# A four-part transformer block on one core: wide q/k bias, folded v bias, context transposes moved out of the first stage

## The chip, the cores and the metric

The kernel runs on one core of one Trainium2 chip. The metric is the device time of one execution in microseconds; lower is better. The engines are TensorE (PE, matmuls; PEld is its weight load), VectorE (DVE), ScalarE (ACT), GpSimd (POOL) and SyncE (SP, which only issues transfers). Each engine works through its own list of instructions in order and waits for others by semaphores (`wait_ge`, `then_inc`).

## What is computed

There are 32 sequences of 64 tokens with 128 features, x, and a context of the same shape. Cut to what matters:

```python
x = x + L0_xattn(layernorm(x), ctx, ctx)   # autocorrelation "attention"
x = x + L0_ffn(layernorm(x))               # 8 experts, 2 per token
x = x + L1_xattn(layernorm(x), ctx, ctx)   # softmax attention with a mask
x = x + L1_ffn(layernorm(x))               # 8 chosen adapters, summed

# L0_xattn
q, k, v = queries @ Wq + bq, keys @ Wk + bk, values @ Wv + bv
corr = irfft(rfft(q) * conj(rfft(k)))      # over the 64 positions, per feature
weights, delay = top_k(corr, 4)
w = softmax(weights)
agg = sum(w[i] * roll(v, -delay[i]) for i in range(4))
out = agg @ Wo + bo
```

The four weights of one feature sum to one, so a constant added to v (its bias) comes out of the aggregation unchanged.

## The kernel before

The 2048 tokens are 16 tiles of 128 (two sequences each). A group is two tiles (PER), so there are eight groups (GROUPS).

**First stage.** Each engine runs a function `step(j, k)` per group; a group passes through it in up to five lags, so at one time an engine works on different parts of several groups. `sweep` calls it: the first lag + 1 steps are written out, the middle ones run in a hardware loop (`Fori`), the last ones are written out again. The steps 5 to 7 are looped on TensorE and VectorE, 5 and 6 on ScalarE, 4 to 6 on GpSimd; the same helper also drives TensorE and ScalarE in the last stage, with its own lag of 5.

What a group goes through, in order: ScalarE normalises x to xh (L580). GpSimd copies two context tiles to ctx_g (L480). TensorE transposes the context (L793), which ScalarE evicts to kT_all for the third part of the block (L615), and takes the Fourier transform of xh and context (L810, L811), which ScalarE evicts to xcf_g (L598). TensorE projects to q, v and k (L847, L852), each 128-column result followed by a narrow matmul that adds the bias at the zero frequency from bias3 (L848, L853). ScalarE evicts q and v in three pieces each (L628 to L636). VectorE multiplies the spectra of q and k (L1172); TensorE transforms back to the correlation (L819, L820), which ScalarE evicts (L604). VectorE takes the maxima (L1135), subtracts (L1138), marks the chosen delays (L1147) and, after ScalarE's exponential (L612), forms the weights (L1164). The weights are transposed (L802) and transformed (L834), multiplied with v's spectrum on VectorE (L1154), transformed back (L827, L828), scaled by VectorE to agg_g (L1126) and multiplied with Wo, again with a bias matmul (L783, L785). VectorE adds x (L1177) and takes statistics; GpSimd forms rstd from the variance (L499); VectorE normalises to xh2 (L1116); TensorE transposes it (L773) and makes the router's logits (L863).

The biases are loaded to three rows of biasf and split by VectorE (`split_biases`, L1082) into bfloat16 parts: the first half (v, k, q) ahead of the stage, the second half (output bias, two of the last stage) in step 1.

**Loads and gathers.** SP issues the loads in one queue (L414 to L440). GpSimd issues nine indirect gathers for the adapters in its steps 0 to 2 (L505, L509), behind the context copy of the step; it waits there for indices that VectorE computes (a_idx, L1103) from four small loads.

**Second stage.** VectorE routes the tokens (L1206 to L1289). Beside it TensorE and ScalarE make keys and values of the third part, `keys_values(0)` to `(8)` (L881, L654), from kT_all. TensorE's order is fixed: three groups, then the counting matmuls for the router (L905, L906), three groups, the 32 table matmuls (L919), the last groups. Then GpSimd gathers the experts' rows (L530), and the eight experts run. The last stage gathers the experts' results (L541) and runs the third and fourth part.

Of the kernel before, what the change touches and what calls it, by code (L numbers as in the profile page):

```python
# [17 lines left out]
BF16 = mybir.dt.bfloat16  # L18
# [76 lines left out]
def build(nc, x, ctx, mask, Wq0, bq0, Wk0, bk0, Wv0, bv0, Wo0, bo0, wg, w1, b1, w2, b2,  # L95
          Wq1, bq1, Wk1, bk1, Wv1, bv1, Wo1, bo1, g0, beta0, WA, bA, ids, weights, consts, out):
    es = ExitStack()
    with es:
# [40 lines left out]
        biasf = sb("biasf", [P, 6 * D])  # L139
        bhi = sb("bhi", [P, 6 * D], BF16)  # L140
        bmid = sb("bmid", [P, 6 * D], BF16)
        bres = sb("bres", [P, 6 * D])
        bias3 = sb("bias3", [P, 6 * D], BF16)
# [15 lines left out]
        ctx_g = sb("ctx_g", [P, PER, D])  # L159
# [75 lines left out]
        b_sel = sb("b_sel", [P, D])  # L235
        a_idx = sb("a_idx", [P, PICKS], I32)
# [60 lines left out]
        s_ctx_copied = sem("s_ctx_copied")  # L297
# [114 lines left out]
        def _(sp):  # L412
# [8 lines left out]
            sp.dma_start(ctx_all[:, 4:16], cv[:, 4:16]).then_inc(s_ctx_in1, 16)  # L421
            sp.dma_start(ids_b[:], ids.partition_broadcast(P)).then_inc(s_ad_in, 16)  # L422
# [41 lines left out]
        def _(pool):  # L464
# [4 lines left out]
            for i, b in ((3, bo0), (4, bo1), (5, beta0)):  # L469
                pool.dma_start(biasf[0:65:32, i * D:(i + 1) * D], b.partition_broadcast(3)).then_inc(s_b1_in, 16)  # L470
# [6 lines left out]
            def copy_ctx(j):  # L477
                if isinstance(j, int) and j in (0, 2):
                    pool.wait_ge(s_ctx_in0 if j == 0 else s_ctx_in1, 16)
                pool.tensor_copy(ctx_g[:], tiles(ctx_all, j)).then_inc(s_ctx_copied, 1)  # L480

# [6 lines left out]
            copy_ctx(0)  # L488
            deviation(1)

            def step(j, k):
                if k < LAST:
                    pool.wait_ge(s_dft, j + 1)
                    copy_ctx(j + 1)
                if k == 1:
                    deviation(2)
                if on(k, 3):
                    pool.wait_ge(s_var2, j - 2)
                    pool.tensor_tensor(rstd2[:], ve2[:], neghalf[:, 0:PER], ALU.pow).then_inc(s_rstd2_ok, 1)  # L499
                if isinstance(k, int) and k < 3:  # L500

                    if k == 0:
# [5 lines left out]
                    for i in range(3 * k, min(3 * k + 3, PICKS)):  # L508
# [5 lines left out]
            sweep(pool, step, 3, LAST)  # L514
# [55 lines left out]
        def _(act):  # L570
# [3 lines left out]
            for i, b in ((0, bv0), (1, bk0), (2, bq0)):  # L574
# [13 lines left out]
            def step(j, k):  # L588
# [24 lines left out]
                if on(k, 0):  # L613
                    act.wait_ge(s_ctxT, j + 1)
# [819 lines left out]
```

## Time and profile before

| what | us |
|---|---|
| three runs: median | 260.72 |
| three runs: lowest, highest | 259.1, 260.87 |
| profiled execution: span, first to last instruction | 256.1 |
| busy in the span: PE, DVE, ACT, POOL | 197.2, 139.7, 118.7, 111.0 |
| mean granted TensorE clock (1 is full) | 0.879 |

The profile gives the span of the profiled execution; the device time of that execution beyond its span is not recorded, so the runs' median stands beside it. Busy time is the sum of an engine's instructions; issuing transfers, semaphores and branches do not count. The first stage, from the first instruction to the router's first reduction, takes 82.5 us of the span; the routing and gathering until the first expert's transposes lasts to 112.7; the experts run to 176.4; the rest is the last stage.

### The profile page before, as it was taken

The numbers are of one execution on the slowest core, as the hardware profiler recorded it, in microseconds if no ns is written. First come the engines' busy times: TensorE is split into PE (matmuls) and PEld (weight loads), VectorE is DVE, ScalarE is ACT, GpSimd is POOL, SyncE is SP. The second block draws the span as 40 slices with busy tenths as digits, with TensorE's granted clock in tenths as the row PEclk, the third lists the DMA queues.
The fourth block names the chain that finished last, engine by engine and source line by source line (L and its number), as shares of the span: only waits on it lengthen the run. The fifth ranks groups of instructions, "written<-read, shape, count | busy, mean of one in ns | idle before, by whom it ended". The sixth has DMA issues, their size and how long they took to land.

```text
span 256.1 us, 4381 instructions
## 1 busy us (share of the span) xinstructions
PE 197.2 (77%) x1177; PEld 151.3 (59%) x1177; DVE 139.7 (55%) x602; ACT 118.7 (46%) x297; POOL 111.0 (43%) x129
## 2 busy tenths in 40 slices
PE   7668799999785983849999999995004585789873
PEld 2468699888564862734677776675002363566652
DVE  3687688887974788780111011111044578898760
ACT  2566787775312351334333455433002444688742
POOL 7168411011121029787655442000678788842320
PEclk9997999999996597576999999999655559999999
DMA  7869960000001000011312222111111111210011
GB/s 226 240 170 333 303 234 24 20 20 20 20 22 44 0 3 3 20 42 45 95 46 72 72 72 72 41 41 41 34 56 44 51 44 41 63 41 22 23 42 41
DMA packets 19547, 18.21 MB, mean 71 GB/s; under 512 B 2444, under 2 KB 15946, under 8 KB 19402
## 3 DMA queue, kind: packets, MB, share of 16 engines
q1 hardware_dynamic: 17080, 13.27, 17.2%
q0 software_dynamic: 2432, 4.73, 6.5%
q8 instruction: 7, 0.11, 0.2%
q14 instruction: 10, 0.08, 0.1%
q10 hardware_dynamic: 18, 0.00, 0.0%
HBM read 13.81 MB, written 4.19 MB: 70 GB/s over the span
## 4 chain that ended last, share of the span: by engine, by line
PE 35%; issue 23%; POOL 20%; DVE 7%; DMA 4%; SPq 4%; ACT 3%; DVEq 2%; POOLq 0%; ACTq 0%
PE bank L941 12%; PE bank L951 11%; POOL y_all L541 8%; POOL h_g L518 3%; POOL rstd L556 2%; PE bank L932 2%; POOL xr_g L530 2%; PE bank L1026 1%; DMA xr_g<-expert_rows_in,row_of 1%; PE bank L979 1%; SPq L422 1%; PE bank L996 1%; POOL rstd L499 1%; POOL a_rows L509 1%; ACT xh_g L702 1%
## 5 line engine op out<-in xcount | busy, mean ns | idle before, releaser
L541 POOL DMA_INDIRECT y_all<-expert_rows_out,from_slot x32 | 30.8, 963 | 33.2 <-DMA expert_rows_out<-y_g 24.5
L530 POOL DMA_INDIRECT xr_g<-expert_rows_in,row_of x32 | 33.4, 1045 | 19.3 <-PE bank L932 9.9
L685 ACT ACTIVATE h_g<-bank,cols 128x512 f32<-128x512 f32 x32 | 22.0, 688 | 33.6 <-PE bank L941 33.6
L941 PE MATMUL bank<-xrT_g,w_g 128*128 128x512 f32 x64 | 31.1, 632 | 0.9 <-ACT xrT_g L678 0.9
L951 PE MATMUL bank<-w_all,h_g 128*128 (+1 forms) x256 | 29.9, 275 | 0.0
L951 PEld LDWEIGHTS bank<-w_all,h_g 128*128 128x128 f32 x256 | 29.3, 192 | 0.5 <-issue 0.5
L499 POOL TENSOR_TENSOR rstd<-ve,cst 128x2 f32<-128x2 f32 x8 | 5.6, 699 | 42.2 <-DVE ve L1195 42.2
L1328 DVE TENSOR_TENSOR y_g<-bank,b_b 128x512 f32<-128x512 f32 x8 | 5.5, 692 | 31.7 <-PE bank L951 31.7
L702 ACT ACTIVATE xh_g<-x_all,nmr,rstd 128x128 f32<-128x128 f32 (+1 forms) x32 | 13.5, 482 | 19.4 <-DVE nmr L1367 19.4
L941 PEld LDWEIGHTS bank<-xrT_g,w_g 128*128 128x128 f32 x64 | 12.4, 205 | 14.1 <-issue 13.9
L556 POOL TENSOR_TENSOR rstd<-ve,cst 128x2 f32<-128x2 f32 (+2 forms) x12 | 12.4, 1034 | 17.4 <-DVE ve L1404 17.3
L1013 PE MATMUL bank<-cst,xh_g 128*128 128x128 f32 x16 | 3.9, 337 | 19.6 <-ACT xh_g L702 19.6
L1296 DVE COPY w_g<-w_all 128x512 f32 (+1 forms) x8 | 3.4, 426 | 21.8 <-PE bank L941 21.8
L518 POOL TENSOR_SCALAR h_g<-count,place 128x128 bf16<-128x128 bf16 x11 | 8.6, 799 | 15.1 <-DVE place L1267 15.1
L1346 DVE SCALAR_TENSOR_TENSOR x_all<-y_all,gate,x_all 128x128 f32<-128x128 f32 x16 | 5.6, 357 | 16.4 <-DMA y_all<-expert_rows_out,from_slot 16.3
L1013 PEld LDWEIGHTS bank<-cst,xh_g 128*128 128x128 f32 x16 | 2.2, 168 | 20.3 <-issue 18.3
L658 ACT ACTIVATE vw_all<-bank 128x256 f32<-128x256 f32 x8 | 3.1, 384 | 16.7 <-PE bank L897 16.7
L580 ACT ACTIVATE xh_g<-x_all,nmr,rstd 128x128 f32<-128x128 f32 (+1 forms) x16 | 6.9, 483 | 4.8 <-DVE nmr L1076 4.8
L895 PEld LDWEIGHTS bank<-wo,vT_g 128*128 128x128 f32 x32 | 6.7, 243 | 4.1 <-ACT vT_g L665 3.2
L895 PE MATMUL bank<-wo,vT_g 128*128 128x128 f32 x32 | 7.7, 355 | 1.8 <-ACT vT_g L665 1.8
L509 POOL DMA_INDIRECT a_rows<-in_L_ffn_W,a_idx x8 | 8.0, 1006 | 2.2 <-issue 2.2
L979 PE MATMUL bank<-kT_all,qT_g 128*128 128x128 f32 (+1 forms) x32 | 7.1, 355 | 2.5 <-ACT qT_g L742 2.4
(219 smaller groups left out, 527.9 us busy)
## 6 DMA issues: line engine op xcount, KB each, us to landing
w_all<-in_L_ffn_w SPq DMA_DIRECT2D x1, 2048.0 KB, 11.4
expert_rows_out<-y_g SPq DMA_DIRECT2D x8, 256.0 KB, 2.6
mask_i<-in_mask_Bx1xS_ik SPq DMA_DIRECT2D x1, 1024.0 KB, 7.9
expert_rows_in<-xh_g SPq DMA_DIRECT2D x8, 128.0 KB, 1.8
out<-fin_g SPq DMA_DIRECT2D x8, 128.0 KB, 1.8
ctx_all<-in_ctx SPq DMA_DIRECT2D x1, 768.0 KB, 7.4
cst<-in_constants SPq DMA_DIRECT2D x1, 576.0 KB, 4.2
x_all<-in_x SPq DMA_DIRECT2D x2, 256.0 KB, 3.5
```

The lines of the kernel that those rows point to most:

```text
L499: pool.tensor_tensor(rstd2[:], ve2[:], neghalf[:, 0:PER], ALU.pow).then_inc(s_rstd2_ok, 1)
L509: pool.indirect_dma_start(out=a_rows[:, i, :], out_offset=None, in_=WA.rearrange("a o d -> (a o) d"), in_offset=bass.IndirectOffsetOnAxis( ...
L518: last = pool.tensor_scalar(hot_place[:, i, :], count16[:], place[:, i // TILES, i % TILES:i % TILES + 1], None, ALU.is_equal)
L530: pool.indirect_dma_start(out=xr_g[:, e % 2, c, :], out_offset=None, in_=xbuf, in_offset=bass.IndirectOffsetOnAxis(ap=row_of[:, e * SC + c ...
L541: pool.indirect_dma_start(out=y_all[:, t, k, :], out_offset=None, in_=ybuf, in_offset=bass.IndirectOffsetOnAxis(ap=from_slot[:, k, t:t + 1 ...
L556: pool.tensor_tensor(rstd3[:].rearrange("p n t -> p (n t)")[:, cols], ve3[:, cols], neghalf[:, cols], ALU.pow).then_inc(s_rstd3_ok, 1)
L685: act.activation(h_g[:, c, :], bank[1 + c][:, :], ACT.Gelu, bias=cols35[:, bass.ds(HC * e + c, 1)]).then_inc(s_gelu, 1)
L702: last = act.activation(dst[:, t, :], src[:, bass.ds(PER * g + t, 1), :].rearrange("p a d -> p (a d)"), ACT.Identity, bias=nmr3[:, n, t:t ...
L895: pe.matmul(o, vT_g[:, j % 2, t * P:(t + 1) * P], wo1[:], start=True, stop=False)
L941: pe.matmul(bank[1 + c][:, :], w1_g[:, c * P:(c + 1) * P], xrT_g[:], start=True, stop=True).then_inc(s_f1, 1)
L951: last = pe.matmul(bank[6][:, s * D:(s + 1) * D], h_g[:, c, s * P:(s + 1) * P], w2_all[:, bass.ds(e, 1), c, :].rearrange("p a d -> p (a d) ...
L979: last = pe.matmul(bank[7][:, t * P:(t + 1) * P], qT_g[:, t * P:(t + 1) * P], kT_all[:, bass.ds(PER * (j - 2) + t, 1), :].rearrange("p a d ...
```

## The change

- The q and k bias are added by one wide matmul of 512 columns (two biases, each repeated for two tiles), issued ahead of the four projections that then accumulate on it, in one bank. The v projection stands alone in another bank, without bias, behind a wait for ScalarE's v eviction, and ScalarE waits for it (s_proj) after the q eviction.
- bv Wo + bo is formed once: SP loads bo to all partitions (vo_b) and bv as a column (bv0_c), VectorE repeats the column (bvo_rep), TensorE multiplies it with Wo ahead of its first step, VectorE adds bo. GpSimd adds the result to x, two tiles a step, and VectorE's addition of x waits for that (s_xb). The bias matmul behind Wo goes.
- bias3 holds four biases in place of six.
- GpSimd's copies of the context go; TensorE reads ctx_all. The context transposes and their evictions move from the first stage's steps into `keys_values`, one group ahead, through banks 0 and 1.
- `sweep` writes out all steps, on all engines, in the first and in the last stage.
- The adapter gathers move from GpSimd's steps 0 to 2 to its steps 3 to 5, behind the rstd of the step.

```diff
-        def sweep(eng, step, lag, last=GROUPS):
-            for j in range(lag + 1):
-                step(j, j)
-            with eng.Fori(lag + 1, last) as j:
-                step(j, lag + 1)
-            for j in range(last, GROUPS + lag):
+        def sweep(step, lag):
+            for j in range(GROUPS + lag):
                 step(j, j)
...
             sp.dma_start(ctx_all[:, 4:16], cv[:, 4:16]).then_inc(s_ctx_in1, 16)
+            sp.dma_start(vo_b[:], bo0.partition_broadcast(P)).then_inc(s_bv0_in, 16)
+            sp.dma_start(bv0_c[:], bv0.unsqueeze(1)).then_inc(s_bv0_in, 16)
             sp.dma_start(ids_b[:], ids.partition_broadcast(P)).then_inc(s_ad_in, 16)
...
 # GpSimd
             deviation(0)
-            copy_ctx(0)
             deviation(1)
             def step(j, k):
-                if k < LAST:
-                    pool.wait_ge(s_dft, j + 1)
-                    copy_ctx(j + 1)
                 if k == 1:
                     deviation(2)
+                if k < GROUPS:
+                    pool.wait_ge(s_xh, j + 1)
+                    if k == 0:
+                        pool.wait_ge(s_vo_ev, 1)
+                    pool.tensor_tensor(tiles(x_all, j), tiles(x_all, j),
+                                       vo_b[:].unsqueeze(1).to_broadcast([P, PER, D]), ALU.add).then_inc(s_xb, 1)
                 if on(k, 3):
                     pool.wait_ge(s_var2, j - 2)
                     pool.tensor_tensor(rstd2[:], ve2[:], neghalf[:, 0:PER], ALU.pow).then_inc(s_rstd2_ok, 1)
-                if isinstance(k, int) and k < 3:
+                if 3 <= k < 6:
...
 # TensorE, projections of a step
+                    pe.matmul(bank[2][:, :].rearrange("p (n t d) -> p n t d", n=2, t=PER), at_dc[:],
+                              bias3[:, 0:2 * D].rearrange("p (n d) -> p n d", n=2).unsqueeze(2).to_broadcast(
+                                  [P, 2, PER, D]), start=True, stop=False, skip_group_check=True)
+                    for n, w in ((0, wq0[:]), (1, wv0k0[:, D:2 * D])):
+                        for t in range(PER):
+                            last = pe.matmul(bank[2][:, (PER * n + t) * D:(PER * n + t + 1) * D], xcf_g[:, n, t, :], w,
+                                             start=False, stop=True, skip_group_check=True)
+                    last.then_inc(s_qv, 1)
+                    if k > 0:
                         pe.wait_ge(s_v_ev, j)
-                    for n, spec, w, part in ((0, 0, wq0[:], 2), (1, 1, wv0k0[:, 0:D], 0)):
...
+                    for t in range(PER):
+                        last = pe.matmul(bank[1][:, t * D:(t + 1) * D], xcf_g[:, 1, t, :], wv0k0[:, 0:D],
+                                         start=True, stop=True)
                     last.then_inc(s_proj, 1)
...
-            sweep(pe, step, 4)
+            pe.wait_ge(s_bv0_rep, 1)
+            pe.matmul(bank[5][:, GC:GC + D], bvo_rep[:], wo0[:], start=True, stop=True).then_inc(s_vo, 1)
+            sweep(step, 4)
...
 # TensorE, second stage
+            def turn_ctx(j):
+                if j == 1:
+                    pe.wait_ge(s_cT_ev, 1)
+                if j > 1:
+                    pe.wait_ge(s_ctxT_ev, j - 1)
+                for t in range(PER):
+                    last = pe.transpose(bank[1 - j % 2][:, t * P:(t + 1) * P], ctx_all[:, PER * j + t, :], ident)
+                last.then_inc(s_ctxT, 1)
+            turn_ctx(0)
             def keys_values(k):
+                if k < LAST:
+                    turn_ctx(k + 1)
                 if k < GROUPS:
                     kv = bank[2 + 3 * (k % 2)]
+                    pe.wait_ge(s_ctxT_ev, k + 1)
...
 # VectorE
             v.wait_ge(s_pset, 7)
-            v.wait_ge(s_b0_in, 48)
+            v.wait_ge(s_b0_in, 32)
             split_biases(0)
+            v.wait_ge(s_c_in, 16)
+            v.wait_ge(s_bv0_in, 32)
+            v.tensor_scalar(bvo_rep[:], ident, 0.0, bv0_c[:], ALU.mult, ALU.add).then_inc(s_bv0_rep, 1)
             statistics(1)
-            v.wait_ge(s_c_in, 16)
+            v.wait_ge(s_vo, 1)
+            v.tensor_tensor(vo_b[:], bank[5][:, GC:GC + D], vo_b[:], ALU.add).then_inc(s_vo_ev, 1)
             v.wait_ge(s_ad_in, 64)
```

ScalarE's `turned_ctx(j)` evicts one transposed group to kT_all; it is called once ahead of its `keys_values` and then one group ahead inside it, as on TensorE.

## Rows read from the trace of the kernel before

**Rows 1.** Busy us by stretch with count, then TensorE clock, DMA share, GB/s.

```profile
49.10:56.30 7.20, 7.03 (x63) 6.54 (x63) 5.82 (x29) 5.36 (x16) 1.05 (x2) 1.00 0.06 18
```

**Rows 2.** Waits of the first 60 us: total us, times, longest.

```profile
DVE xh_g L1116 <- POOL rstd L499: 3.8, 4, 1.1
...
PE bank L793 <- POOL ctx_g L480: 3.1, 2, 2.3
```

**Rows 3.** Order of time, POOL and DVE: start us, duration us, idle before.

```profile
37.12 0.71 POOL L499 TENSOR_TENSOR rstd<-ve,cst 128x2 f32<-128x2 f32 x1 [6.62 <-DVE ve L1195]
...
37.87 0.67 DVE L1116 TENSOR_SCALAR xh_g<-x_all,mv,rstd 128x128 f32<-128x128 f32 x2 [0.76 <-POOL rstd L499]
...
63.52 0.68 DVE L1172 TENSOR_TENSOR qk_g<-q_g,bank 128x512 f32<-128x512 f32 x1
```

**Rows 4.** Order of time, the first 15 us.

```profile
1.68 5.40 PE L760 MATMUL bank<-ones 128*128 128x512 bf16 x13 [1.68 <-POOL ones L466]
...
6.55 3.28 SPq L422 DMA_DIRECT2D ids_b<-in_L_ffn_ids  x1
...
9.17 0.60 ACT L598 ACTIVATE xcf_g<-bank 128x512 f32<-128x512 f32 x1 [1.25 <-PE bank L811]
...
10.78 0.27 SPq L425 DMA_DIRECT2D w_c<-in_L_ffn_weights  x1
...
13.55 0.23 DVE L1103 TENSOR_SCALAR a_idx<-ids_b,cst 128x8 int32<-128x8 int32 x1 [1.55 <-DMA w_c<-in_L_ffn_weights]
...
14.16 0.67 DVE L1172 TENSOR_TENSOR qk_g<-q_g,bank 128x512 f32<-128x512 f32 x1
```

**Rows 5.** DMA issues: KB each, us from issue to landing.

```profile
ctx_all<-in_ctx SPq DMA_DIRECT2D x1, 768.0 KB, 7.4
```

**Rows 6.** Order of time on TensorE, 22 to 24 us.

```profile
22.02 0.64 PE L810 MATMUL bank<-cst,xh_g 128*128 128x128 f32 x2
...
23.71 0.39 PE L819 MATMUL bank<-cst,qk_g 128*128 128x128 f32 x2
...
23.93 0.39 PE L820 MATMUL bank<-cst,qk_g 128*128 128x128 f32 x2
```

**Rows 7.** Order of time, 18 to 26 us.

```profile
18.95 0.37 ACT L615 ACTIVATE kT_all<-bank 128x256 f32<-128x256 f32 x1
...
21.90 0.17 DVE L1076 SCALAR_TENSOR_TENSOR nmr<-mv,rstd 128x8 f32<-128x8 f32 x1 [0.75 <-POOL rstd L485]
21.99 0.35 DVE L1084 CAST bhi<-biasf 128x384 bf16<-128x384 f32 x1
...
24.69 0.35 DVE L1094 CAST bias<-bres 1x384 bf16<-1x384 f32 x1
...
25.88 0.40 POOL L480 COPY ctx_g<-ctx_all 128x256 f32<-128x256 f32 x1
25.92 0.66 DVE L1138 TENSOR_TENSOR diff_g<-corr_g,top 128x256 f32<-128x256 f32 x1
```

**Rows 8.** Granted TensorE clock in tenths, 40 slices of 6.4 us.

```profile
PEclk9997999999996597576999999999655559999999
```

**Rows 9.** Groups by line: busy us, mean ns, idle us before.

```profile
L509 POOL DMA_INDIRECT a_rows<-in_L_ffn_W,a_idx x8 | 8.0, 1006 | 2.2 <-issue 2.2
...
L848 PE MATMUL bank<-bias,at_dc 128*128 128x128 bf16 x28 | 6.1, 219 | 0.0
...
L1138 DVE TENSOR_TENSOR diff_g<-corr_g,top 128x256 f32<-128x256 f32 x8 | 3.6, 454 | 0.6
```

**Rows 10.** Order of time, second stage, TensorE and DVE.

```profile
82.41 1.22 PE L886 MATMUL bank<-kT_all,wk 128*128 128x256 f32 x2
...
89.49 0.28 PE L905 MATMUL bank<-hot,before 128*128 128x256 bf16 x1
...
90.55 0.68 DVE L1248 TENSOR_TENSOR_SCAN run_s<-cst,bank 128x256 f32<-128x256 f32 x1
...
112.73 1.08 PE L932 MATMUL bank<-cst,xr_g 128*128 128x128 f32 x4 [1.30 <-DMA xr_g<-expert_rows_in,row_of]
```

More of the change, by code:

```diff
@@ L235, in build @@
         b_sel = sb("b_sel", [P, D])
+        vo_b = sb("vo_b", [P, D])
+        bvo_rep = sb("bvo_rep", [P, P])
+        bv0_c = sb("bv0_c", [P, 1])
         a_idx = sb("a_idx", [P, PICKS], I32)
@@ L475, in _ @@
             pool.wait_ge(s_c_in, 16)
[L477 to L480, printed above, removed]
             def deviation(part):
@@ L507, in step @@
                                                 ).then_inc(s_abg, 16)
-                    for i in range(3 * k, min(3 * k + 3, PICKS)):
+                    for i in range(3 * (k - 3), min(3 * (k - 3) + 3, PICKS)):
                         pool.indirect_dma_start(out=a_rows[:, i, :], out_offset=None,
@@ L751, in _ @@
             act.activation(warm[:, 0:1], warm[:, 1:2], ACT.Exp)
-            sweep(act, step, 5)
+            sweep(step, 5)
         @block.tensor
@@ L778, in project @@
                         pe.wait_ge(s_agg, j - 2)
-                        if k == 3:
-                            pe.wait_ge(s_bset, 2)
                         for t in range(PER):
-                            o = bank[6][:, GC + t * D:GC + (t + 1) * D]
-                            pe.matmul(o, agg_g[:, 2 * t:2 * t + 2, :].rearrange("p s l -> p (s l)"), wo0[:],
-                                      start=True, stop=False)
-                            last = pe.matmul(o, at_all[:], bias3[:, 3 * D:4 * D], start=False, stop=True)
+                            last = pe.matmul(bank[6][:, GC + t * D:GC + (t + 1) * D],
+                                             agg_g[:, 2 * t:2 * t + 2, :].rearrange("p s l -> p (s l)"), wo0[:],
+                                             start=True, stop=True)
                         last.then_inc(s_outp, 1)
-                if on(k, 0):
-                    pe.wait_ge(s_ctx_copied, j + 1)
-                    if k > 0:
-                        pe.wait_ge(s_ctxT_ev, j)
-                    for t in range(PER):
-                        last = pe.transpose(bank[4][:, GC + t * P:GC + (t + 1) * P], ctx_g[:, t, :], ident)
-                    last.then_inc(s_ctxT, 1)
                 if on(k, 2):
                     pe.wait_ge(s_chosen, j - 1)
-                    if k == GROUPS:
-                        pe.wait_ge(s_ctxT_ev, GROUPS)
                     if k > 2:
@@ L810, in step @@
                         pe.matmul(bank[0][:, t * P:(t + 1) * P], xh_g[:, t, :], fwd, start=True, stop=True)
-                        last = pe.matmul(bank[0][:, GC + t * P:GC + (t + 1) * P], ctx_g[:, t, :], fwd,
+                        last = pe.matmul(bank[0][:, GC + t * P:GC + (t + 1) * P], ctx_all[:, PER * j + t, :], fwd,
                                          start=True, stop=True)
@@ L895, in keys_values @@
                         pe.matmul(o, vT_g[:, j % 2, t * P:(t + 1) * P], wo1[:], start=True, stop=False)
-                        last = pe.matmul(o, at_all[:], bias3[:, 4 * D:5 * D], start=False, stop=True)
+                        last = pe.matmul(o, at_all[:], bias3[:, 2 * D:3 * D], start=False, stop=True)
                     last.then_inc(s_vw, 1)
@@ L1042, in _ @@
             pe.wait_ge(s_masked, 1)
-            sweep(pe, step, 5)
+            sweep(step, 5)
         @block.vector
@@ L1082, in split_biases @@
             def split_biases(half):
-                cols = slice(3 * D * half, 3 * D * (half + 1))
+                cols = slice(2 * D * half, 2 * D * (half + 1))
                 v.tensor_copy(bhi[:, cols], biasf[:, cols])
@@ L1197, in step @@
                     v.reciprocal(rs_all[:, bass.ds(j - 1, 1), :], ssum[:])
-            sweep(v, step, 4)
+            sweep(step, 4)
             def whole(ap):
```

62 lines of the change are left out of this document (32 added, 30 removed).

## The prediction

> **What bounds the kernel now.** I read first the busy time by stretch. In a settled step of the first stage TensorE (PE) is busy 7.03 us of 7.20, VectorE (DVE) 5.82, ScalarE (ACT) 5.36, GpSimd (POOL) 1.05 [rows 1]: PE looks like the bound, and most of the change takes work from PE. The waits correct this. DVE stands still once in each settled step, for POOL's rstd: four waits, 3.8 us together [rows 2]. Each DVE step ends by sending a variance to POOL and the next begins with what comes back, so DVE's work plus that round trip is a closed ring, and its period is what the steps show; PE's queue merely fills nearly as much. In order of time, the one unrolled step of this kind has 0.76 us of idle there, of which POOL's rstd takes 0.71 [rows 3]; the three looped ones have 1.0 each ((3.8 - 0.76)/3). The ring holds nothing of PE.
>
> Then the queue of input loads and the first 15 us: SP's issue of ids_b, next behind the last context load, takes 3.28 us, and DVE does not get w_c, the fourth small load behind it, before 13.55 [rows 4]. The context load lands 7.4 us after its issue at 5.62, at 13.0 [rows 5]. PE's warm-up ends at 7.08, and the first qk product runs at 14.16 [rows 4], the eighth at 63.52 [rows 3]. I use these two as the stage's milestones.
>
> **Start of the stage: a new wait.** Two loads (vo_b, bv0_c) now stand behind the context load, ahead of ids_b. DVE waits for both before bvo_rep, and PE waits for bvo_rep before its first step. Queued behind that DVE wait are statistics(1) and the adapter's small operations; behind PE's wait, all of the stage. SP's later loads move by two issues and hide. The landing is bounded by the context's, 13.0, and by w_c's, 13.55: I take 13.3. Were the loads not held up by the context at all, they would be there some 3 us after SP is free at 9.83 (w_c: issued 10.78, seen 13.55, so 2.8 [rows 4]): 12.6, the lower end.
>
> From there: bvo_rep 0.25 (the a_idx operation took 0.23); the 128-column vo matmul 0.2 to 0.4; four Fourier matmuls at 0.22 start to start [rows 6], 0.9; to ACT's end of xcf 0.7, with its 0.60 [rows 4]; one wide bias matmul of 512 columns and four f32 matmuls, 1.1; then three q evictions, each about the 0.37 of the context eviction [rows 7], with the hand-over 1.4. That puts qk at 17.9 at the full clock. But PE will have been idle from 7.08 to 13.5. After an idle of 2.3 us [rows 2] a pair of matmuls took 0.64 us, and 0.39 from 23.71 on [rows 6]; the granted clock had fallen to the lower of its levels, 1.2 GHz, and came back to 2.4 (the slice of 19 to 26 us shows 7 tenths [rows 8]). At the lower level PE's part of 2.2 doubles and qk comes at 20.1. I take the Fourier matmuls slow and half of the projections, 19.4: **+5.2 us** at the first milestone (bounds +3.7 and +6.0, or +3.0 with the early landing).
>
> **Given back over the steps.** (a) The context eviction, 0.37 of ACT between exp and the q evictions [rows 7], leaves the path to the second qk, where DVE's softmax product is then the limit: -0.3. (b) The gathers leave POOL's steps 0 to 2. There POOL delivered the last rstd late and DVE waited 0.75 [rows 7]; now that wait is gone, -0.75. What is late next is nothing of POOL: the ring of DVE. PE's 2.3 us wait for ctx_g vanishes too [rows 2], but DVE was busy beside it, so it counts zero. (c) The second half of the bias splitting, 21.99 to 25.04 in seven operations on 384 columns [rows 7], now covers 256: -0.7. It lies on DVE's path in that step. (d) Unrolling: three of the four rstd waits fall from about 1.0 to 0.76 (3.8 less four times 0.76 [rows 2, 3]): -0.75.
>
> (e) PE loses two transposes a step, and eight bias matmuls of 0.22 busy time [rows 9] shrink to one wide one. At most 2 us of PE time a step, and **zero** on the path: the ring covers it, about 7.0 us without loop cost. If that cover is not there, see the first rival. The v bias costs DVE nothing per step, the x and bias addition goes to POOL.
>
> (f) POOL's eight additions of 256 columns: a copy of as many took 0.40 [rows 7]; two inputs at most twice that, 0.8. POOL has over 6 us idle ahead of each rstd [rows 3], so they hide, except in steps 3 to 5 where the gathers now stand behind the rstd: step 3 issues four of 1.0 with 0.3 idle between [rows 9], 5.2 in all, plus 0.8 and the rstd's 0.71, 6.7 of a 7.0 us period. They still fit. Beside DVE they can hurt: diff_g took 0.66 while the POOL copy ran [rows 7], where the other seven averaged 0.42 ((3.6 - 0.66)/7 [rows 9]). I take half of such a hit in most steps, **+0.4** (0 to 2).
> The Trainium skill (SBUF — State Buffer, section "SBUF: two separate sides") says that VectorE operations with two SBUF inputs and GpSimd operations exclude each other for a whole instruction. The row's 0.24 agrees in sign and is less than the copy's 0.40. Taken whole, that rule of the Trainium skill would give the sum of the third rival. By the same skill's GPSIMD Engine Reference (section 3.1, 2.6 cycles an element) the addition is an estimated 0.56 us.
>
> Step sum to the eighth qk: 5.2 - 0.3 - 0.75 - 0.7 - 0.75 + 0.4 = +3.1. The drain of the stage saves two narrow bias matmuls ahead of the last x1, but DVE is busy with its normalisation until nearly then: -0.1.
>
> **The second stage pays for the moved transposes.** PE runs here at the lower clock for long (5 to 7 tenths in six of the seven slices from 77 to 122 us [rows 8]). Before: PE starts the key and value matmuls at 82.41, three groups later counts at 89.49, and DVE takes the counts up at 90.55 [rows 10]; with 0.4 of counting the slack is 0.6. Now four groups of two transposes stand ahead of the count. A pair starts 0.44 (full clock) to 0.88 later, so 1.8 to 3.5 us more PE work, less the slack: +1.2 to +2.9. ACT's eight evictions of 0.37 run between. PE's added work brings the return of the clock no later in the best case: I take **+1.4** (0 to 3). The groups before the table hide in PE's wait for the marks; the last transpose pair, 0.9, fits the 1.30 us that PE waits for xr_g [rows 10]. Loops unrolled in the last stage: 0 (-0.3 to 0), as POOL's gathers set its pace.
>
> **Sum:** +3.1 - 0.1 + 1.4 = +4.4 on the profiled span of 256.1, 260.5. The median of the runs, 260.72, lies 4.6 above that span; their spread is 1.8. I let the 4.6 stand: 265.1.
>
> **Rivals.**
> 1. *PE is the bound after all.* For it: 7.03 of 7.20 busy. Against: the DVE waits for POOL. Then the four settled periods fall from 7.0 to about 6.3 (7.2 less 0.44 of transposes, less eight bias matmuls at half their busy time, 0.9, plus 0.4 for the wide one): 2.8 less, 262.3.
> 2. *Not slower: the loads land early.* SP's 3.28 us stall could be the ring of descriptors, not the data; were vo_b and bv0_c in by 9.5, PE would start under 2 us late, and qk would be set by DVE's a_idx wait, shifted by two issues: +0.9 in place of +5.2, total 260.8. It decides at the landing: below 9.8 this rival, above 12.5 the forecast. Against it stands w_c's arrival behind the context.
> 3. *POOL's additions block DVE* in each of eight steps for their full 0.4 to 0.8, 3.2 to 6.4 us, not 0.4 in all: 268 to 271. For it the 0.66 of diff_g; against, the additions can mostly run beside DVE operations that read PSUM or one tile.
> The exclusion that the Trainium skill states (SBUF — State Buffer, the section named above) would give this result, and the one row bears it out in part.
> 4. *The change does more than it costs*: 1 and 2 together, with the transposes hidden behind the softmax: 265.1 - 2.8 - 4.3 - 1.4 = 256.6.
>
> **Chances.** Forecast 0.60, rivals 0.11, 0.13, 0.09 and 0.07. A change of 1%, 2.6 us, is about what the measurement can tell from none. The forecast's own range is 261.5 (full clock, transposes nearly hidden) to 268; its lower tenth counts as same. Slower: 0.54 + 0.09 + 0.03 of rival 1 = 0.66; same: 0.06 + 0.08 + 0.12 = 0.26; faster: 0.08. The range for 8 in 10 runs from 260.9, taking in half of rival 2 and all of 1, to 268.7.
>
> **What would show it.** PE's first Fourier matmul near 14 behind bvo_rep, with DVE waiting for bv0_c before; the first qk at 19 to 20; matmul pairs of 0.64 there. The settled period 7.0, with PE idle 0.7 or more in it, and DVE's wait for rstd 0.76 in each. POOL's rstd not later in steps 4 to 6. The count on PE over 1 us after hot is ready. The prediction is wrong if PE starts before 10, if the settled period falls clearly under 6.9, or if the count still waits for DVE.

## The result, and the profile after

The changed kernel takes 264.58 us (median of 4 runs, 263.56 to 265.44), the kernel before 259.91 on the same chip (4 runs, 258.32 to 260.87): ratio 1.0183, 95% interval [1.0125, 1.0242]. The forecast was 265.1 with a range of 260.9 to 268.7, and slower was the likeliest sign. The profiled execution has a span of 261.8 and lasted 263.56, so 1.8 us lie around the span. All ratios below are to the kernel before on the same chip. They leave out executions that were over 1.5% slower than the fastest of their kernel; the medians hold them.

The start of the stage, in order of time (start us, duration us, engine, line; in brackets the idle time before it and what ended it):

```profile
6.71 3.79 SPq L422 DMA_DIRECT2D vo_b<-in_L_xattn_bo  x1
...
10.54 0.43 SPq L423 DMA_DIRECT2D bv_c<-in_L_xattn_bv  x1
...
14.28 0.29 DVE L1112 TENSOR_SCALAR bvo_rep<-cst,bv_c 128x128 f32<-128x128 f32 x1 [4.42 <-DMA bv_c<-in_L_xattn_bv]
...
14.72 0.77 PE L864 MATMUL bank<-wo,bvo_rep 128*128 128x128 f32 x2 [8.01 <-DVE bvo_rep L1112]
15.28 0.63 PE L804 MATMUL bank<-cst,xh_g 128*128 128x128 f32 x2
...
18.28 1.06 PE L842 MATMUL bank<-wq,xcf_g 128*128 128x128 f32 x4
...
20.23 0.38 ACT L622 ACTIVATE q_g<-bank 128x256 f32<-128x256 f32 x1 [1.65 <-PE bank L842]
...
21.51 0.69 DVE L1187 TENSOR_TENSOR qk_g<-q_g,bank 128x512 f32<-128x512 f32 x1 [4.68 <-ACT q_g L624]
```

Read it from below. The first qk product comes at 21.51, 7.35 us after the one of before [rows 4]. It waits for q, q for the projections of q and k, whose two rows take 1.06 each (0.61 at the full clock), these for the Fourier pairs at 0.63 (0.39 at the full clock, [rows 6]). TensorE had been idle for 8.01 us, until bvo_rep, and bvo_rep waited 4.42 for bv0_c.

The same kernel by stretch (the columns are those of [rows 1]):

```profile
14.70:21.50 6.80, 6.09 (x27) 5.73 (x28) 1.98 (x14) 2.58 (x7) 1.71 (x2) 0.50 0.72 197
54.41:61.36 6.95, 6.30 (x51) 5.81 (x51) 5.79 (x30) 4.97 (x15) 4.15 (x5) 1.00 0.16 47
```

The granted clock is 0.50, the lower level of 1.2 GHz, through the whole first step. In a settled step TensorE has 6.30 us of work where it had 7.03 [rows 1], 12 matmuls fewer, and the step is 0.25 shorter, not 0.73.

Where the time went is told by the eight qk products, from which the table gives four, with the time from the eighth to the end of the span. The experiments that follow are in it too; each row is one execution.

| kernel | 1st | 2nd to 3rd | 4th to 8th | 8th | 8th to end |
|---|---|---|---|---|---|
| before | 14.16 | 8.11 | 28.65 | 63.52 | 192.6 |
| after | 21.51 | 6.50 | 28.36 | 68.69 | 193.1 |
| e1_loads_first | 15.09 | 8.02 | 28.36 | 63.78 | 192.7 |
| e2_warm | 18.45 | 8.02 | 28.37 | 67.16 | 192.8 |
| e3_pefill | 20.68 | 6.50 | 28.34 | 67.85 | 193.2 |
| e4_unroll (of before) | 14.99 | 6.87 | 27.80 | 62.54 | 192.7 |
| e5_fill | 15.64 | 6.51 | 28.36 | 62.83 | 193.1 |
| e6_ring | 15.35 | 6.33 | 26.84 | 61.06 | 193.2 |
| e7_turn | 17.54 | 6.33 | 28.35 | 64.81 | 193.0 |
| e8_all | 13.94 | 6.32 | 26.82 | 60.20 | 192.7 |
| e9_noadd | 16.86 | 7.29 | 27.87 | 64.34 | 192.0 |
| e10_gather | 16.23 | 8.13 | 29.39 | 66.16 | 192.7 |
| e11_best | 14.35 | 6.32 | 26.98 | 60.75 | 192.9 |
| e12_unroll_ring (of before) | 14.60 | 7.77 | 28.14 | 63.49 | 193.8 |

After against before: +7.35 at the first product, +5.45 at the third, +5.17 at the eighth, +5.7 at the end. Nearly all of the loss is there at the first product, a quarter of it is given back by the third, and some 0.5 is added behind the eighth. The size of the first loss varies: e3, whose first step is that of the changed kernel, has its first product at 20.68, 0.83 earlier, with an issue of vo_b of 2.38 in place of 3.79.

### The profile page after: what moved, and what is told of

Read it like the earlier page. It is cut to its first block, busy times and chain, and to the rows that moved or that the text cites. A ratio compares the mean times of both kernels' runs of the same rounds, so it can differ in the third digit from the quotient of the medians.

```text
span 261.8 us, 4139 instructions
## 1 busy us (share of the span) xinstructions
PE 192.9 (74%) x1123; PEld 147.3 (56%) x1123; DVE 138.7 (53%) x604; ACT 118.4 (45%) x297; POOL 112.5 (43%) x128
## 4 chain that ended last, share of the span: by engine, by line
PE 36%; issue 17%; POOL 15%; DVE 13%; DMA 5%; ACT 5%; DVEq 4%; SPq 4%; POOLq 0%; ACTq 0%
PE bank L952 12%; PE bank L962 11%; POOL y_all L539 7%; POOL h_g L516 3%; POOL rstd L554 2%; POOL rstd L498 2%; DVE picked L1162 2%; POOL xr_g L528 1%; SPq L422 1%; PE bank L943 1%; DVEq L1195 1%; DMA bv_c<-in_L_xattn_bv 1%; DMA y_all<-expert_rows_out,from_slot 1%; PE bank L990 1%; DMA xr_g<-expert_rows_in,row_of 1%
## 5 line engine op out<-in xcount | busy, mean ns | idle before, releaser
L952 PE MATMUL bank<-xrT_g,w_g 128*128 128x512 f32 x64 | 31.8, 643 | 0.9 <-ACT xrT_g L682 0.9
L706 ACT ACTIVATE xh_g<-x_all,nmr,rstd 128x128 f32<-128x128 f32 x32 | 13.5, 483 | 19.9 <-DVE nmr L1383 19.9
L482 POOL TENSOR_TENSOR rstd<-ve,cst 128x4 f32<-128x4 f32 (+1 forms) x3 | 3.7, 1234 | 18.3 <-DVE ve L1082 16.4
L596 ACT ACTIVATE xcf_g<-bank 128x512 f32<-128x512 f32 x8 | 4.8, 596 | 11.0 <-PE bank L805 11.0
L794 PE MATMUL bank<-cst,s_g 128*128 128x128 f32 x16 | 3.5, 300 | 8.5 <-DVE s_g L1179 8.5
L578 ACT ACTIVATE xh_g<-x_all,nmr,rstd 128x128 f32<-128x128 f32 x16 | 6.9, 482 | 4.9 <-DVE nmr L1087 4.9
L1007 PE MATMUL bank<-x_all,cst 128*128 128x256 f32 x16 | 5.5, 423 | 4.9 <-DVE nmr L1383 4.3
L1037 PE MATMUL bank<-xT_g,wq 128*128 128x256 f32 x16 | 7.2, 537 | 2.3 <-ACT xT_g L730 1.9
```

The source lines that it names most:

```text
L578: last = act.activation(xh_g[:, t, :], x_all[:, bass.ds(PER * j + t, 1), :].rearrange("p a d -> p (a d)"), ACT.Identity, bias=nmr1[:, bass ...
L706: last = act.activation(dst[:, t, :], src[:, bass.ds(PER * g + t, 1), :].rearrange("p a d -> p (a d)"), ACT.Identity, bias=nmr3[:, n, t:t ...
L952: pe.matmul(bank[1 + c][:, :], w1_g[:, c * P:(c + 1) * P], xrT_g[:], start=True, stop=True).then_inc(s_f1, 1)
L1037: pe.matmul(bank[2][:, 0:GC], wq1[:], xT3_g[:], start=True, stop=True).then_inc(s_qp, 1)
```

## The experiments

The theory at this point: the loss is TensorE and DVE waiting for two small loads that stand behind a 768 KB context load, made dearer by the clock that falls meanwhile; the settled steps cannot pay it back, since a ring of DVE and POOL sets their length. Rivals: TensorE sets the settled steps; POOL's additions; the transposes moved to the second stage.

**The loads, issued earlier** (code shortened, semaphores left out).

```
 sp.dma_start(dst, w)                       # the four first-layer weights
+sp.dma_start(vo_b[:], bo0.partition_broadcast(P))
+sp.dma_start(bv0_c[:], bv0.unsqueeze(1))
 sp.dma_start(x_all[:, 4:8], ...); sp.dma_start(x_all[:, 8:16], ...); sp.dma_start(ctx_all[:, 4:16], ...)
-sp.dma_start(vo_b[:], ...); sp.dma_start(bv0_c[:], ...)
```

> The kernel after with one edit: the loads of vo_b and bv0_c are issued right behind the four first-layer weights instead of behind the 768 KB context load. The broadcast vo_b still takes its 3.8 us to issue, so bv0_c is issued at about 8.4 instead of 10.54. Theory (the late landing of bv0_c holds DVE's bvo_rep, and with it TensorE's first matmul): bv0_c lands between 10.7 and 12.4, TensorE starts 2.3 to 3.5 us earlier than 14.72, the eighth q/k product comes earlier by as much (68.69 to about 65.2 to 66.4), and the time falls from 264.6 to about 261 to 262. Rival A (the landing is covered by other work; the loss is in the settled steps): the eighth product and the time stay within 0.5 us. Rival B (the clock's fall, not the wait, is the cost): TensorE starts earlier, but its pairs of the first step still take 0.63, and of the gain in the start less than half is left at the second product.

Measured: 258.23 us, ratio to before 0.9976 [0.9934, 1.0018]; the kernel after has 1.0183. Two DMA issues moved up give back 2.1%, some 5.4 us: the whole loss. The first product comes at 15.09, 6.4 earlier, more than the 2.3 to 3.5 of my theory. In order of time, the issuing queue and TensorE:

```profile
4.61 0.43 SPq L419 DMA_DIRECT2D vo_b<-in_L_xattn_bo  x1
...
7.21 2.56 SPq L424 DMA_DIRECT2D ids_b<-in_L_ffn_ids  x1
...
9.42 0.46 PE L864 MATMUL bank<-wo,bvo_rep 128*128 128x128 f32 x2 [3.59 <-DVE bvo_rep L1112]
...
11.86 1.06 PE L842 MATMUL bank<-wq,xcf_g 128*128 128x128 f32 x4
```

My expectation had vo_b's own issue as slow (3.8 us). It takes 0.43. The slow issue is that of whatever stands next behind the 768 KB: ids_b before (3.28, [rows 4]), vo_b after (3.79), ids_b again here (2.56). So bv0_c was in before DVE asked for it at 8.99. Rival A falls. Rival B is not borne out in this execution: the Fourier pairs take 0.39, only the projections 1.06, and of 6.42 gained at the first product, 6.43 stand at the second. That is one execution: in e7, e9 and e10, which keep the early loads, the pairs of the first step take 0.63 again and the first product comes at 16.23 to 17.54. And at the third product only 4.91 are left here (29.11 against 34.02). That asked for the next experiments.

**The clock alone.** `WARM_UP = 50` in place of 13, nothing else.

> The kernel after with 50 warm-up matmuls instead of 13, so that TensorE is busy until about 14.3, when bv0_c lands; no wait is changed. Theory: what the idle stretch of 8 us costs besides the wait itself is the lower granted clock of the first step (pairs of 0.63 instead of 0.39, projections 1.06 instead of 0.61); with the clock kept, the first q/k product comes 1.5 to 2.5 us earlier than 21.51 and the time falls by 1.5 to 2 us. Rival (the clock comes back in any case before it matters, the waits for the biases, ScalarE's normalisation and POOL's power set the step): first product within 0.5 us of 21.5, time the same.

Measured: 262.00, ratio 1.0140 [1.0064, 1.0217]. The first product came 3.06 earlier. bvo_rep began at 13.38 here (14.28 after), as SP's slow issue took 2.55 and not 3.79; the other 2.16 are the clock, 1.00 in the stretch of the first step where it was 0.50. That part came as expected. The time followed less than expected, and the two intervals overlap (the kernel after has 1.0183 [1.0125, 1.0242]): the third step takes 8.02 where after has 6.50, so 1.52 of the 2.16 are given back.

**Why the third step differs.** After, e1 and e2 have the same instructions in it. (Two extracts: first DVE in after, then DVE and TensorE in e1_loads_first.)

```profile
27.52 0.69 DVE L1187 TENSOR_TENSOR qk_g<-q_g,bank 128x512 f32<-128x512 f32 x1
...
30.76 0.61 DVE L1150 MAX8 top<-corr_g 128x8 f32<-128x64 f32 x4
```

```profile
21.09 0.69 DVE L1187 TENSOR_TENSOR qk_g<-q_g,bank 128x512 f32<-128x512 f32 x1
...
25.50 0.61 DVE L1150 MAX8 top<-corr_g 128x8 f32<-128x64 f32 x4 [1.09 <-ACT corr_g L602]
...
21.12 0.48 PE L794 MATMUL bank<-cst,s_g 128*128 128x128 f32 x2 [2.55 <-DVE s_g L1179]
...
22.26 0.64 PE L804 MATMUL bank<-cst,xh_g 128*128 128x128 f32 x2
```

From the second product to the maxima: 3.24 us after, 4.41 in e1, 4.78 before (20.46 to 25.24). DVE's own work is as short in e1 as in after; it then waits 1.09 for corr_g, since TensorE's pairs take 0.64 after an idle time of 2.55.

```
+if k == 2:
+    for t in range(11): pe.transpose(bank[4][:, GC + ...], ctx_all[:, t % 4, :], ident)   # read by nobody
 if on(k, 2): pe.wait_ge(s_chosen, j - 1)
```

> The kernel of the earlier loads (e1_loads_first) with 11 more transposes on TensorE, read by nobody, in one place: in the third step, where TensorE sat idle for 2.55 us until s_g. It tells why the third step takes 8.02 us in e1_loads_first (and 8.11 in the kernel before) and 6.50 in the kernel after, whose work is the same as e1's. Theory (the granted clock fell to the low level in the idle time: e1's pairs took 0.64 there, those of the kernel after 0.39): the pairs of the third step take 0.39, DVE's wait for corr_g (1.09) goes, the third period falls by 1.1 to 1.5 us, and the time by about as much (258.2 to 257). Rival (the third step is set by DVE's bias split and POOL's power, and the late start of the kernel after only hid these): period and time within 0.4 us of e1's.

```profile
21.65 0.69 DVE L1190 TENSOR_TENSOR qk_g<-q_g,bank 128x512 f32<-128x512 f32 x1
...
24.89 0.61 DVE L1153 MAX8 top<-corr_g 128x8 f32<-128x64 f32 x4
...
21.68 0.44 PE L797 MATMUL bank<-cst,s_g 128*128 128x128 f32 x2 [0.90 <-DVE s_g L1182]
...
22.40 0.39 PE L807 MATMUL bank<-cst,xh_g 128*128 128x128 f32 x2
```

The mechanism is confirmed in the trace: pairs of 0.39, no wait for corr_g, a third step of 6.51, and an eighth product 0.95 earlier than e1's although the first was 0.55 later. The time did not confirm it: 259.56, ratio 1.0033 [0.9994, 1.0071], against e1's 0.9976 [0.9934, 1.0018]. The profiled execution, 257.69, is the fastest of the ten. What the others lost isn't in any trace here, and stays open; that the filling hurts where the clock has already fallen is a guess.

After's own third step keeps the full clock without filling. Why is not shown. That the clock had already fallen once, in the first step, does not explain it, for in e10 it was low in the first step and fell in the third again:

```profile
10.00 0.64 PE L804 MATMUL bank<-cst,xh_g 128*128 128x128 f32 x2
...
22.16 0.44 PE L794 MATMUL bank<-cst,s_g 128*128 128x128 f32 x2 [2.44 <-DVE s_g L1179]
...
23.24 0.64 PE L804 MATMUL bank<-cst,xh_g 128*128 128x128 f32 x2
```

In e9 it is the same. Nor does the idle time ahead of the step tell: the clock fell with 2.28 before, 2.35 in e9 and 2.55 in e1, and stayed with 2.10 in after and 2.31 in e3.

**Is TensorE the bound of the settled steps?**

```
+if 3 <= k < GROUPS:
+    for t in range(3): pe.transpose(bank[4][:, GC + ...], ctx_all[:, t, :], ident)          # read by nobody
```

> The kernel after with three more transposes on TensorE (about 0.6 us, of a context tile into columns that nobody reads) at the start of each of the steps 3 to 7, where TensorE waits for s_g. It tells whether TensorE's removed matmuls could have shortened the settled steps. Theory (the ring of DVE and POOL sets the period of 7.0 us, and TensorE has 0.7 us to spare): the period stays within 0.1 of 7.0, TensorE's idle time before the transposes of s_g goes to about 0.1, and the time stays within 0.5 us. Rival (TensorE sets the period, its idle time being only pipeline gaps): each of five periods grows by 0.5 to 0.6, and the time by 2.5 to 3 us.

```profile
53.57:60.52 6.95, 6.68 (x54) 6.04 (x54) 5.79 (x29) 4.97 (x15) 4.15 (x5) 1.00 0.16 49
```

The settled step is 6.95 with 6.30 us of TensorE and 6.95 with 6.68; 263.30, ratio 1.0189 [1.0109, 1.0269], that of after. The rival falls. (The added work was 0.38 busy, not the 0.6 that I gave it.)

**The transposes back in the first stage**, on the kernel of the earlier loads: `turn_ctx` goes from the second stage into the step, with its eviction.

> The kernel of the earlier loads with the context transposes put back into the steps of the first stage (straight from the context tile, evicted by ScalarE where the kernel before had it), and none in the second stage. Theory (ring of DVE and POOL, TensorE with 0.7 us to spare; the second stage pays for them): the settled period stays at 7.0 to 7.1, the second stage's start gets 0.4 us shorter (what the kernel after lost there), the time 0 to 0.7 us shorter than e1's 258.2. Rival (taking them out of the steps is where the change gains): the period grows to 7.2, as in the kernel before, and the time by about 1 us.

```profile
50.53:57.48 6.95, 6.57 (x53) 5.93 (x53) 5.79 (x30) 5.24 (x16) 4.15 (x5) 1.00 0.16 47
```

258.26, ratio 0.9944 [0.9909, 0.9980] against e1's 0.9976; the intervals overlap. The settled step is the same 6.95, and from the eighth product to the end it takes 193.0, e1 192.7. Where the context is transposed makes no difference that these runs can show, in either stage. Its first step had the clock low (first product 17.54) and its third not (6.33), as in after, but here TensorE's idle time in the third step is broken by the transposes (1.32 and 0.34).

**Unrolling alone**, on the kernel before.

> The kernel before with one part of the change: the loops of the two sweeps are unrolled on every engine. Theory (as in the prediction's term for unrolling, about 0.75 us over the settled steps of the first stage, and next to nothing in the last): 0.3 to 1 us faster than the kernel before. Rival A: the branches of the loops lie beside other engines' work, no difference (within 0.3 us). Rival B: the longer instruction streams are fetched late and cost: slower by 0.5 to 3 us, spread over all stages.

```profile
48.69:55.64 6.95, 6.95 (x62) 6.55 (x62) 5.81 (x29) 5.35 (x16) 1.05 (x2) 1.00 0.08 21
```

258.35, ratio 0.9960 [0.9914, 1.0006], not to be told from none by the time. The trace is plainer: fourth to eighth product 27.80 in place of 28.65. The unrolled step is 6.95, and TensorE is busy in all of it: without loops, TensorE's work and the ring are equally long in the kernel before. Its third step is shorter too, 6.87 in place of 8.11, though the gathers, the context copy and the bias split are those of before:

```profile
21.56 0.69 DVE L1166 TENSOR_TENSOR qk_g<-q_g,bank 128x512 f32<-128x512 f32 x1 [0.51 <-issue]
22.16 0.16 DVE L1070 SCALAR_TENSOR_TENSOR nmr<-mv,rstd 128x8 f32<-128x8 f32 x1
...
25.34 0.61 DVE L1129 MAX8 top<-corr_g 128x8 f32<-128x64 f32 x4
```

The second product comes 1.10 later than before, and DVE then finds rstd there (nmr reads it, without a wait): POOL ends it at 21.90, and at 21.87 before, where DVE asked earlier and waited 0.75 [rows 7].

**POOL's additions and the gathers.** Without the additions (`s_xb` and its wait gone; the output then lacks the folded bias), and with the gathers back (`if k < 3` in place of `if 3 <= k < 6`), both on the kernel of the earlier loads:

> The kernel of the earlier loads (e1_loads_first) without POOL's eight additions of vo_b into the x tiles and without DVE's wait for them; the output lacks the folded bias (bo0 + bv0 Wo0). It measures the prediction's term for these additions. Theory (prediction's f, +0.4 us, by single collisions with DVE): the settled periods are those of the unrolled kernel before (7.00, 6.95, 6.95, 6.90) instead of 7.00, 7.07, 6.95, 7.33, and the eighth product comes 0.5 us earlier against the third one. Rival A (the additions lie beside DVE's work and the longer periods have another cause): the periods stay. Rival B (they hold DVE's port in every step): more than 1 us less.

> The kernel of the earlier loads with the adapter gathers back in POOL's steps 0 to 2, as in the kernel before. The prediction gave 0.75 us to moving them (term b: DVE waited 0.75 for POOL's rstd behind gathers and a context copy). Theory of the prediction: DVE waits 0.5 to 0.8 us for rstd of the third part again, second product to third 8.0 to 8.8 us. Theory formed since: the four gathers of step 0 end at about 19.6 and the power 1.65 later at about 21.2, just before DVE asks for it at 21.70, so that without the copy of 0.64 in front of it the gathers cost nothing here; and as TensorE's low clock sets the third step in e1 in any case, the third product moves by less than 0.3 us. Time within 0.7 us of e1's 258.2 in both.

Without the additions the four settled steps take 27.87, as in e4's 27.80, and 0.49 less than e1's 28.36; 257.62, ratio 0.9899 [0.9835, 0.9964], which overlaps e1's. (Its first product is late, 16.86, as TensorE ran the whole first step at the lower clock.) The last settled step of e1 shows the collision; under it the same operation of e9_noadd:

```profile
59.40 0.71 POOL L494 TENSOR_TENSOR x_all<-x_all,vo_b 128x256 f32<-128x256 f32 x1
...
59.44 1.01 DVE L1131 TENSOR_SCALAR xh_g<-x_all,mv,rstd 128x128 f32<-128x128 f32 x2 [0.75 <-POOL rstd L498]
```

```profile
60.30 0.60 DVE L1125 TENSOR_SCALAR xh_g<-x_all,mv,rstd 128x128 f32<-128x128 f32 x2 [0.75 <-POOL rstd L492]
```

Normalising xh2 takes 1.01 beside the addition and 0.60 without.

The gathers were a surprise: 261.55, ratio 1.0096 [1.0058, 1.0134]. DVE does not wait for the last rstd (POOL ends it at 22.44, DVE asks at 22.94), and the third step is 8.13 against 8.02, as my newer theory had it. But the settled steps take 7.44, 7.31, 7.33 and 7.31:

```profile
53.76 0.71 POOL L498 TENSOR_TENSOR rstd<-ve,cst 128x2 f32<-128x2 f32 x1 [5.91 <-DVE ve L1211]
54.44 0.73 POOL L494 TENSOR_TENSOR x_all<-x_all,vo_b 128x256 f32<-128x256 f32 x1
...
54.51 1.01 DVE L1131 TENSOR_SCALAR xh_g<-x_all,mv,rstd 128x128 f32<-128x128 f32 x2 [0.75 <-POOL rstd L498]
```

POOL's next addition is released with xh (ScalarE), and with nothing else to do POOL runs it at once behind rstd, just as DVE starts on xh2. In steps 3 to 5 of the changed kernel gathers stand between the two, and the addition comes some 2.5 us later (in e1 at 55.00, rstd being done at 52.45), beside operations of DVE that it hurts less. The move of the gathers helps in the settled steps, where the prediction saw nothing. The traces hold 1.03 of the 3.3 us between the two medians in these steps and 0.11 in the third; the first product's 1.14 lies behind bvo_rep (9.01, as in e1), in an execution whose clock was lower in that stretch, and what is left is not explained.

**Shortening the ring.** On the kernel of the earlier loads, order alone:

```
 DVE:  -normalise()  ahead of the maxima        +normalise()  behind max and diff
 PE:   -corr behind the DFT                     +corr ahead of it; turn_xh2() behind the q/k projections
 ACT:  corr_g evicted ahead of xcf_g, xT2_g behind the three evictions of q
```

> The kernel of the earlier loads with another order inside the steps: DVE normalises xh2 after the maxima and differences of the next group instead of ahead of them, so that POOL's power (rstd) runs beside DVE's maxima; to feed these, TensorE takes corr ahead of the DFT and ScalarE evicts it first; the transposes of xh2 go behind the q/k projections and their eviction behind those of q. No work is added or taken away. Theory (a ring of DVE's 6.25 us and POOL's 0.75 us sets the period of 7.0): the period falls to TensorE's 6.3 to 6.5, 0.5 to 0.7 us in each of five steps, the time by 2 to 3.5 us against e1's 258.2. Rival (some other wait, such as ScalarE's evictions of q or TensorE's transposes, is as late): the period stays at 6.9 to 7.0.

```profile
47.52:54.28 6.76, 6.21 (x51) 5.86 (x51) 5.85 (x28) 5.07 (x15) 4.56 (x6) 1.00 0.18 50
```

256.83, ratio 0.9886 [0.9790, 0.9981]. The settled step falls to 6.76, and DVE no longer waits for rstd. The four settled steps lose 0.47, 0.30, 0.20 and 0.55 against e1, less than the 0.5 to 0.7 that I expected; a new wait appeared. In the waits of the last three of them (total us, times, longest) TensorE stands for the evicted transposes of xh2:

```profile
PE bank L863 <- ACT xT_g L616: 1.7, 3, 0.6
```

> The kernel before with its sweeps unrolled (e4_unroll) and the same order inside the steps as in e6_ring, nothing else: TensorE keeps its separate bias matmuls and the context transposes. It tells what the matmuls that the change removes are worth where the ring of DVE and POOL is shorter. Theory (with the ring shortened TensorE's 7.0 us of work sets the period here, 6.2 in e6_ring): periods of 6.9 to 7.2, no better than e4_unroll's 6.95, so that the change's savings on TensorE were real and only stood behind the ring. Rival (the removed matmuls were hidden or pipelined work, worth nothing in any order): periods of 6.75 to 6.8 as in e6_ring.

```profile
49.19:56.34 7.15, 6.99 (x63) 6.63 (x60) 5.86 (x28) 5.38 (x16) 1.09 (x2) 1.00 0.07 21
```

259.75, ratio 0.9999 [0.9973, 1.0025]. The kernel before, unrolled, with the same order: 7.15 a step, TensorE busy 6.99 of it. So the matmuls that the change removes are worth 0.39 a step (7.15 - 6.76) once DVE no longer waits for rstd, and nothing before. The two kernels differ in POOL's additions and the context copies as well, which the difference holds too.

Two combinations, to beat both kernels:

> The earlier loads, 25 warm-up matmuls instead of 13 (TensorE busy until about 9.2, when bvo_rep is there), the gather indices computed after the first q/k product instead of ahead of it, the fill of e5_fill and the order of e6_ring together. Theory: first product 1 to 2 us earlier than e1's 15.09 (projections at the high clock), third period 1.1 to 1.5 shorter, settled periods 0.5 to 0.7 shorter: 252 to 255 us, ratio to the kernel before 0.972 to 0.985. Rival: the gains cover each other (what one step gains, the next waits for), no better than the best of e5_fill and e6_ring alone.

> The parts of e8_all without its fill, and in the order of e6_ring two more moves: TensorE turns xh2 between the q and the k projection instead of behind both, and ScalarE evicts it ahead of q instead of behind it. In e6_ring TensorE waited 0.56 us in every step for the eviction of xh2's transposes. Theory (that wait is what is left of the ring's gain, TensorE busy 6.2 of 6.77): periods of 6.3 to 6.5, eighth product at 58 to 59.3, time 254 to 256, ratio to the kernel before 0.977 to 0.987. Rival (q comes later by the eviction ahead of it, and the product with it): periods of 6.7 to 6.9 as in e6_ring.

e8_all: 256.19, ratio 0.9871 [0.9799, 0.9943]; e11_best: 256.10, 0.9883 [0.9821, 0.9946]. Both are faster than the kernel before by 1.2 to 1.3%, short of what I gave them, and not to be told from e6_ring or from each other. The first product came at 13.94 and 14.35, 1.15 and 0.74 before e1's; that much of the start was in e8's expectation. e11's second order took TensorE's wait for the eviction away and put another in its place, its rival: q comes later, the product with it, and the waits now show

```profile
PE bank L805 <- DVE qk_g L1187: 1.3, 3, 0.5
```

with steps of 6.73 to 6.78.

## Why the prediction held, and which of its steps did not

The time and the sign held, the time by luck in part. The start cost 2.15 more than forecast and the second stage 1.0 less. What the steps give back came out as forecast (-2.18 from the first product to the eighth, forecast -2.1), but most of it is a third step that held the full clock; in e1 the same steps give back 0.67. The span was 1.3 us longer than forecast (+5.7, not +4.4), and what lies around it 2.8 shorter (1.8, not the 4.6 between the median of the runs shown and the one profiled span), while the median lies 1.0 above the profiled run.

- **What bounds the settled steps**: right. DVE waits for rstd 0.74 to 0.76 in each, TensorE is idle 0.66 to 0.76, and neither 0.38 more work on it (e3) nor the transposes (e7) move the step. Rival 1 falls. In one point it was too simple: in the kernel before, without its loops, TensorE's work is as long as the ring (e4).
- **Start, +5.2**: the wait and its place were right, the term was mis-sized: +7.35 (+6.5 in e3, which has the same start), beyond its upper bound of +6.0. bvo_rep began at 14.28, not behind a landing of 13.3, and the lower clock lasted through all of the first step, not half of the projections. Rival 2 asked the right question, where the stall of SP comes from. In the kernel as changed the loads came at 14.1, and the rival falls. With the two loads ahead of the context load (e1) they are there in time, and the first product stands at +0.93, near the rival's +0.9, right behind DVE's a_idx, as it had it; whether the stall behind that load is one of data or of descriptors, no run shows.
- **(a) Context eviction, -0.3**: -0.29 (second product less first); with the eviction back in the step (e7) it is -0.01.
- **(b) and (c), rstd and bias split, -1.45**: second to third product 1.61 less. The sum looks right, the steps behind it were not. DVE's way to the maxima did get shorter by 1.54 (4.78 to 3.24). But in e1, with the same work, it yields 0.09, as TensorE's low clock takes its place; that the kernel after kept the full clock there is luck: the prediction does not say so, and no run shows why. And e4 gains 1.24 in this step with nothing of (b) or (c) changed: the wait for rstd hung on when the second product came. Whether the gathers delayed that rstd stays open. Back in their place (e10) they cause no wait, but the second product is 1.88 later there than before. POOL's context copy of 0.64 ahead of it was not tried alone.
- **(d) Unrolling, -0.75**: -0.85 from the fourth product to the eighth (e4).
- **(e) TensorE's savings, 0**: right (e3, e7), and e12 shows what covers them.
- **(f) Additions, +0.4**: +0.49 in the four settled steps (e9). The third step of e9 is 0.73 shorter than e1's as well; there an addition of e1 runs beside the second operation on diff_g, which takes 0.70 and in e9 0.17. The addition takes 0.78 on average, near the prediction's own bound of 0.8. The estimate from the Trainium skill's GPSIMD Engine Reference (section 3.1) was 0.56. The rule of exclusion in the Trainium skill (SBUF — State Buffer, "SBUF: two separate sides"), taken whole, would hold DVE to the addition's end in the row of e1 above, 0.67. The traces agree that a collision costs DVE, but there it lost 0.41. Nor does each addition collide: rival 3 asked for 0.4 to 0.8 in every step, and falls.
- **Drain, -0.1**: +0.17. The last rstd is 5.34 later, the eighth product 5.17: the drain gained nothing.
- **Second stage, +1.4**: the step that failed. The prediction named the sign itself: the count over 1 us after hot is ready. Hot is ready at 94.77 (94.05 and 0.72), and TensorE, in order of time:

```profile
87.74 1.11 PE L884 MATMUL bank<-cst,ctx_all 128*128 128x128 f32 x4
...
91.00 0.59 PE L884 MATMUL bank<-cst,ctx_all 128*128 128x128 f32 x2
...
94.98 0.27 PE L916 MATMUL bank<-hot,before 128*128 128x256 bf16 x1
```

It counts 0.2 after hot, as against 0.07 before (88.70 and 0.72, [rows 10]): the transposes are hidden behind the routing on DVE. The first four took 1.11 and the next two 0.59, and the clock was back at the full level some 3.2 us after the stage began on TensorE, where it took 5.8 before. Why it came back sooner, no run shows. From the last rstd to POOL's first mark the stage lost 0.38 (15.80 before, 16.18 after), and that is not the transposes' either: e7, which has none in this stage, takes 16.19, and e4, which only unrolls, 16.10. In after, e1 and e7 a wait of DVE stands in this stretch that was not there before and that the profile puts to no other engine; in after:

```profile
96.15 0.19 DVE L1260 TENSOR_TENSOR gate<-col 128x32 f32<-128x32 f32 x1 [0.45 <-issue]
```

Rival 4 falls with the start: its early landing is e1, which reaches 0.9976 of the kernel before, where 256.6 would be 0.984, as TensorE's savings were not there to be had.

So the change as a whole, its two loads put right, is worth nothing that can be measured (e1, 0.9976 [0.9934, 1.0018]). In e1's trace: first product +0.93, second step -0.30, third -0.09, settled steps -0.85 for unrolling and +0.5 for the additions.

## What to carry to other kernels

Ask of every new operand at the start which transfer stands ahead of it in its queue: two small loads behind a 768 KB one cost some 5.4 us, and issuing them three loads earlier cured it. Before work is taken off an engine that looks full, find the closed ring that sets the period; here it ran through DVE and POOL, and an order that broke it took 1.5 us off the four settled steps (e6 against e1; the medians lie 0.9% apart, with intervals that overlap), the work removed by itself nothing. And compare a step's gain in executions with the same clock and the same start: a step may look shorter only because the clock stood higher in it, or because it began later and found its operand there.

## What the runs showed of the hardware that I had not expected

- The long DMA issue belongs to the place, not the load: the issue next behind the 768 KB load takes 2.34 to 4.00 us in all fourteen profiled executions, whichever of two loads it is (ids_b 2.34 in e4 to 4.00 in e10, vo_b 2.38 in e3 to 3.79 after), where the same vo_b takes 0.43 ahead of it.
- The clock's fall in the third step cost 1.5 us (8.02 in e2, 6.50 after), and it comes and goes between executions with nearly the same step: it fell with the first step at the full clock (e2) and with the first step at the lower one (e9, e10), and it did not fall in after, e3 and e7. In e8 and e11, with another order in the step, it was full in both. What decides it is open.
- The same POOL addition (0.71 to 0.74) stretches DVE's normalisation from 0.60 to 1.01 where it starts 0.04 to 0.07 ahead of it, while DVE's multiplication with an operand from PSUM (sv_g) takes 0.67 beside an addition (after, 60.18) and 0.68 without (67.50).
